# Down chains of a mixture-of-experts layer inside the attention loop: six of twelve chains moved, their low half over 192 columns

## What was changed

- Two down chains each stand behind the odd gate and up chunk of iterations 3, 4 and 5 (n = 0 to 5); n = 6 and 7 go between the last transposes, and n = 8 to 11 follow.
- The low-part matmuls of a down chain take 192 columns in place of 256.
- The bank pairs of the gate and up chunks 8 to 11 are now 1, 0, 0, 1 (`pair_of`), and the waits of chunks and chains follow the new order: down n = 0, 2, 4, 6 waits until `hidden` of chunk 6, 8, 10, 11 is done.
- On VectorE, from iteration 4 on, `gated` and `hidden` of the odd chunk and two `combine` stand ahead of `row_max`; the combines of 6 to 11 remain at the end. The wait for the router's weights moves to the first chain that needs them.
- On ScalarE the copy of the attention's output moves from the end of iterations 1, 3, 5 to the head of iterations 2, 4, 6.

```diff
+        def pair_of(c):
+            return GU0 + 2 * ([0, 1] * 4 + [1, 0, 0, 1])[c]
...
 # gate_up
-                if c >= 2:
+                if c == 8 or c == 10:
+                    wait(pe, S["hts"], g, HC, c)
+                elif c == 9 or c == 11:
+                    wait(pe, S["comb"], g, CS, c - 7)
+                elif c >= 2:
                     wait(pe, S["hts"], g, HC, c - 1)
...
-                    dst = bank(GU0 + 2 * (c % 2) + up, 128, TOK)
+                    dst = bank(pair_of(c) + up, 128, TOK)
...
 # down
-                if n in (0, 2):
-                    wait(pe, S["hts"], g, HC, HC - 1 + n // 2)
+                if n % 2 == 0 and n < 8:
+                    wait(pe, S["hts"], g, HC, (7, 9, 11, 12)[n // 2])
...
-                if n >= 4:
+                if n >= 8:
                     wait(pe, S["comb"], g, CS, n - 3)
...
-                    cols = 2 * D if hs is h_hi else 256
+                    cols = 2 * D if hs is h_hi else D
...
 # step, TensorE
                     if ffn:
-                        gate_up(g + -1, 2 * k, attn) if k < PH else down(g + -1, 0)
-                        if k == PH:
-                            down(g + -1, 1)
+                        gate_up(g + -1, 2 * k, attn) if k < PH else down(g + -1, 6)
                     if attn and k >= 1:
                         transpose_p(g, 2 * k - 1)
                     if ffn:
-                        gate_up(g + -1, 2 * k + 1, attn) if k < PH else down(g + -1, 2)
-                        if k == PH:
-                            down(g + -1, 3)
+                        gate_up(g + -1, 2 * k + 1, attn) if k < PH else down(g + -1, 7)
+                        if 3 <= k < PH:
+                            down(g + -1, 2 * k - 6)
+                            down(g + -1, 2 * k - 5)
...
                 if ffn:
-                    for n in range(4, CS):
+                    for n in range(8, CS):
                         down(g + -1, n)
...
 # step, ScalarE
+                    if attn and k in (2, 4, 6):
+                        out_features(g, k - 2)
                     if attn and k >= 1:
                         copy_pT(g, 2 * k - 2)
...
-                    if attn and k in (1, 3, 5):
-                        out_features(g, k - 1)
...
 # combine, VectorE
                 if n == 0:
+                    wait(dve, S["st_out"], g, 16 * OUT_MOVES, 0)
+                if n == NT:
                     wait(dve, S["cws"], g, 1, 1)
-                    wait(dve, S["st_out"], g, 16 * OUT_MOVES, 0)
...
 # step, VectorE
-                    if attn and k < PH:
+                    if attn and k < 4:
                         row_max(g, k)
                     if ffn and k >= 1:
                         gated(g + -1, 2 * k - 1)
                         hidden(g + -1, 2 * k - 1)
+                    if ffn and k >= 4:
+                        combine(g + -1, 2 * k - 8)
+                        combine(g + -1, 2 * k - 7)
+                    if attn and 4 <= k < PH:
+                        row_max(g, k)
...
                 if ffn:
-                    for n in range(4):
+                    for n in (6, 7):
                         combine(g + -1, n)
                 if attn:
                     out_features(g, OC - 1)
                 if nxt:
                     features_low(xT, (1, 2), S["xev_a"], g + 1, S["xev_d"])
-                if ffn:
-                    for n in range(4, 7):
-                        combine(g + -1, n)
                 if nxt2:
                     score_stats(g + 2)
                 if ffn:
-                    for n in range(7, 10):
+                    for n in (8, 9):
                         combine(g + -1, n)
                 if nxt2:
                     score_dots(g + 2)
                 if ffn:
-                    for n in range(10, CS):
+                    for n in (10, 11):
                         combine(g + -1, n)
```

More of the change, by code:

```diff
@@ L636, in tanh_gate @@
                     wait(act, S["h_los"], g, HC, c - 3)
-                af(th[:, c % 4, :], bank(GU0 + 2 * (c % 2), 128, TOK), ACT.Tanh, scale=0.5).then_inc(S["tanhs"], 1)
+                af(th[:, c % 4, :], bank(pair_of(c), 128, TOK), ACT.Tanh, scale=0.5).then_inc(S["tanhs"], 1)
             def high_hidden(g, c):
@@ L868, in gated @@
                 t = th[:, c % 4, :]
-                v.scalar_tensor_tensor(out=t, in0=t, scalar=1.0, in1=bank(GU0 + 2 * (c % 2), 128, TOK), op0=ALU.add,
+                v.scalar_tensor_tensor(out=t, in0=t, scalar=1.0, in1=bank(pair_of(c), 128, TOK), op0=ALU.add,
                                        op1=ALU.mult).then_inc(S["silus"], 1)
@@ L875, in hidden @@
                 v.scalar_tensor_tensor(out=th[:, c % 4, :], in0=th[:, c % 4, :], scalar=0.5,
-                                       in1=bank(GU0 + 2 * (c % 2) + 1, 128, TOK),
+                                       in1=bank(pair_of(c) + 1, 128, TOK),
                                        op0=ALU.mult, op1=ALU.mult).then_inc(S["hts"], 1)
```

## The computation

```python
def _L0_attn_ref(x, w_qkv, w_out, b_out):      # 12 heads of 64, D = 192
    qkv = jnp.einsum('bnd,de->bne', x, w_qkv)
    ...
    attn = jax.nn.softmax(dots, axis=-1)
    out = jnp.einsum('bhnm,bhmd->bhnd', attn, v)
    return jnp.einsum('bne,ed->bnd', out, w_out) + b_out

def _expert(x, gw, uw, dw):                    # 192 -> 384 -> 192
    return jax.nn.silu(x @ gw) * (x @ uw) @ dw
shared_out = _expert(x, shared_gate, shared_up, shared_down)
routing_probs = jax.nn.sigmoid(x @ router_w + routing_bias)
scores, indices = jax.lax.top_k(routing_probs, 2)   # of 3 experts
...
h = h_kept
h = h + attn(_layernorm(h))
h = h + shared_out + sum_e combine_w[e] * expert_e(_layernorm(h))
```

## The kernel as it stood

| | |
|---|---|
| time, median of 3 | 2239.57 us (2239.53 to 2240.86) |
| the profiled execution: its own time, its span | 2239.39 us, 2237.6 us |
| PE busy, of the span | 2171.4 us (97%), 18560 matmuls |
| DVE busy | 1676.1 us (75%) |
| ACT busy | 1321.1 us (59%) |
| POOL busy | 781.5 us (35%) |
| mean granted TensorE clock | 0.988 |
| PE's share of the chain that ended last | 95% |
| of it the gate and up products (L485), the down chains (L503) | 27%, 15% |

### Its profile

How to read it: one execution, slowest core, us unless ns; L and a number is a source line. 1 busy time by engine, 2 the same in 40 slices (tenths; PEclk the granted TensorE clock), 3 DMA queues, 4 the chain that set the end, 5 groups by cost and what they waited for, 6 DMA issues and landing times.

```text
span 2237.6 us, 59539 instructions
## 1 busy us (share of the span) xinstructions
PE 2171.4 (97%) x18560; PEld 2072.3 (93%) x18560; DVE 1676.1 (75%) x5336; ACT 1321.1 (59%) x5147; POOL 781.5 (35%) x1179
## 2 busy tenths in 40 slices
PE   3799999999999999999999999999999999999997
PEld 3699999999999999999999999999999999999997
DVE  5587777787777777777777777777777777777765
ACT  4466555666555666555666555666555676555662
POOL 3133333433333333333333333333323333323323
PEclk9699999999999999999999999999999999999998
DMA  7011111001111011110011110011110011110000
GB/s 187 11 28 37 36 36 31 14 26 36 36 36 31 10 31 36 36 35 25 16 31 36 36 35 26 14 31 36 36 33 22 20 32 36 36 32 22 16 21 10
DMA packets 60803, 72.25 MB, mean 32 GB/s; under 512 B 14820, under 2 KB 46820, under 8 KB 60760
## 3 DMA queue, kind: packets, MB, share of 16 engines
q1 hardware_dynamic: 51544, 63.02, 10.4%
q0 software_dynamic: 9216, 8.69, 1.6%
HBM read 28.78 MB, written 8.55 MB: 17 GB/s over the span
## 4 chain that ended last, share of the span: by engine, by line
PE 95%; issue 1%; DMA 1%; ACT 1%; DVE 1%; POOL 0%; SPq 0%; POOLq 0%; DVEq 0%; ACTq 0%
PE ps L485 27%; PE ps L503 15%; PE ps L413 14%; PE ps L516 8%; PE ps L416 8%; PE ps L436 7%; PE ps L444 7%; PE ps L461 7%; PE ps L376 2%; PE ps L358 1%; DMA h<-in_x_dram,idx 1%; DMA qk<-in_L_ffn_router_w_dram 1%; ACT p L623 1%; PE ps L368 0%; POOL h L1115 0%
## 5 line engine op out<-in xcount | busy, mean ns | idle before, releaser
L1174 POOL TENSOR_TENSOR h_lo<-th,h_hi 128x348 fp32r<-128x348 f32 x384 | 356.5, 946 | 460.9 <-ACT h_hi L642 459.9
L623 ACT ACTIVATE p<-ps,nmx 87x87 f32<-87x87 f32 x1536 | 489.4, 337 | 12.5 <-DVE nmx L853 11.2
L485 PE MATMUL ps<-yT,w_hi 128*128 128x348 f32 x1536 | 495.5, 323 | 0.0
L485 PE MATMUL ps<-yT,w_rest 128*128 128x348 f32 x1536 | 369.6, 322 | 0.0
L503 PE MATMUL ps<-w_down,h_hi 128*116 128x384 f32 x1152 | 331.3, 343 | 0.0
L623 ACT ACTIVATION_READ_ACCUMULATOR p<-ps,nmx 87x1 f32 x1536 | 322.1, 210 | 0.0
L485 PEld LDWEIGHTS ps<-yT,w_hi 128*128 128x128 f32 x1536 | 291.7, 190 | 0.0
L1115 POOL DMA_INDIRECT h<-in_x_dram,idx x96 | 126.3, 1316 | 468.4 <-issue 435.6
L485 PE MATMUL ps<-yT,w_lo 128*128 128x348 f32 x768 | 277.0, 361 | 6.3 <-DVE th L875 4.4
L485 PEld LDWEIGHTS ps<-yT,w_rest 128*128 128x128 f32 x1536 | 269.5, 188 | 0.0
L503 PE MATMUL ps<-w_down,h_lo 128*116 128x256 f32 x1152 | 260.8, 281 | 0.0
(11 more groups left out here) (127 smaller groups left out, 4529.0 us busy)
## 6 DMA issues: line engine op xcount, KB each, us to landing
v<-vt SPq DMA_DIRECT2D x64, 240.0 KB
xt<-in_x_dram SPq DMA_DIRECT2D x32, 336.0 KB
v<-vt SPq DMA_DIRECT2D x64, 144.0 KB
out_dram<-acc SPq DMA_DIRECT2D x32, 252.0 KB
v<-vt SPq DMA_DIRECT2D x64, 48.0 KB
v<-vt SPq DMA_DIRECT2D x64, 39.0 KB
v<-vt SPq DMA_DIRECT2D x64, 30.0 KB
h<-in_x_dram,idx POOLq DMA_INDIRECT x96, 4.0
```

The source lines that it names most:

```text
L485: last = mm(dst, w[:, c0:c0 + 128], yT[:, xk, :], start=(k == 0), stop=(k == 4))
L623: af(p[:, u % 2, b, :], ps[0:KEEP, u % 2, b * KEEP:(b + 1) * KEEP], ACT.Exp, scale=-1.0, bias=nmx[:, u // 2 % 2, u % 2, b:b + 1], accum_ou ...
L1174: q.tensor_tensor(h_lo[:, c, :], th[:, c % 4, :], h_hi[:, c, :].bitcast(F32), ALU.subtract).then_inc(S["h_los"], 1)
```

## A guess before measuring

TensorE was taken to bound the kernel, busy for 97% of the span. 2239.6 - 24 (narrower low part) + 18 (new waits) = about 2234, stated as 2232 us since waits may be partly smaller; range 2212 to 2305.

## Timing with the edit

| | before | after |
|---|---|---|
| time, median | 2240.22 us (2239.53 to 2241.18, 4 runs) | 2255.81 us (2253.61 to 2257.37, 4 runs) |
| span of the profiled execution | 2237.6 us | 2251.8 us |
| length of a steady step, from the traces | 67.13 us | 67.54 us |

What follows compares the result with a forecast made beforehand.

Steps and rivals of the forecast that it cites:

- the narrower low part: Down chains' low matmuls, 192 columns for 256: starts 98 ns apart instead of 119, some 21 ns on each of 1152, 24 us saved.
- new waits: First moved chain waits for `hidden` of the even chunk, about 0.2 us late, three iterations of 31 steps: about 18 us.
- the two sums on VectorE: VectorE's combines in the iterations with moved chains: they fit into the time the two chains add ahead of the next scores.
- floor of 98 ns: Least distance between low matmul starts, taken from six transposes with 128 weight columns that stream only 116 columns.
- The way to the other side: Low matmuls: fp32r under 256 columns may run at 162 ns, 43 ns more on 1152; about 2305 us. Chance of slower: 0.35.
- no idle time in a step: TensorE in a steady step: almost no idle time, so moving six down chains into iterations 3 to 5 removes nothing by itself.

## Looking back

### Why the prediction was wrong

It forecast 2232 us and a faster kernel, as a difference of two small terms: the narrower low part of the down weights (192 columns in place of 256) should save 24 us, and new waits should cost 18 us. The kernel took 2255.8 us in place of 2240.2, 15.6 us more. Both terms were of the right kind and both were mis-sized, in the same direction: the waits cost 29 us, and the width saved 12.7 us where it was changed alone.

**The main cause: TensorE waits three times in a step for VectorE.** The change puts two down chains behind the odd gate and up chunk of three iterations, and the first of the two writes the bank pair that `hidden` of the even chunk still reads. The prediction named this wait and read 0.2 us for it from iteration 4 of the kernel before, where `hidden` ended at 1832.26 us and TensorE went on at 1832.13. After the change the weight loads of the chains waited 93 times, three in each of 31 steps. From the distances on TensorE the waits cost 0.29, 0.36 and 0.29 us in iterations 3, 4 and 5: from the start of the odd chunk to the end of its two chains it is 3.75, 3.82 and 3.75 us, against 3.46 in iteration 3 of a kernel in which VectorE did `hidden` earlier and the wait was gone. That is 0.94 us in a step, 29 us in 31 steps, not 18. Two things were missing. The chain starts 0.22 us late in iteration 3, about what was read; but after the wait the second weight load has not run ahead, and the second matmul starts 0.27 us after the first instead of 0.20. And in iteration 4 the two sums on VectorE, which the prediction took to fit into the time before the next scores, held the row maximum back by 0.09 us. The move alone, at 256 columns, made the kernel 31.4 us slower. With only the product with v put ahead of the two chains, so that `hidden` is done when they start, the changed kernel took 2235.1 us, 20.7 us less.

**The narrower low part saved half of what was forecast.** The prediction took a floor of 98 ns between the starts of two low matmuls and so 21 ns for each of 1152, 0.063 us in a chain of three low and three high ones. The low ones gained more: over the whole traces they keep 93 ns to the next start, where they kept 118. The weight loads on the two sides of a narrow matmul now start 98 to 101 ns apart. The Trainium skill, in "TensorE: Matmul & The Clock Gate", section "LDWEIGHTS (loading the stationary operand)", gives a load P / 1.2 ns for P columns, which for 116 columns is an estimate of 97 ns. By that rule, the trace agrees. What the prediction left out is that the high matmuls beside them became slower: the three of a steady chain keep 0.55 us where they kept 0.51, and their mean was 354 ns in place of 343 with the width changed alone. So a steady chain fell from 0.88 to 0.83 us, 0.05 and not 0.063, which would be 19 us over all chains. The rest went to other work: with the width changed alone the last of the twelve chains waits about 0.10 us in each step for a sum on VectorE, and that kernel took 2226.75 us, 12.7 us less than before.

The floor of 98 ns fits the distance of the weight loads, but partly by luck. The prediction read it from six transposes that start 98 ns apart, and took this for the load of their 128 weight columns. But they are fp32 and stream 116 columns, which is 0.84 ns per column, just the pace of the output projection (162 ns for 192 columns). So that distance needs no weight load to explain it.

**The sum.** The step took 66.68 us with the width changed alone and 67.54 us after the whole change, 0.86 us more, beside 0.94 us of waits; the last chain's 0.10 us, which the changed kernel does not lose, is of the size of the difference. In time, 2240.2 - 12.7 + 29 makes 2256.5 us, beside a measured 2255.8; that this is so close is in part chance, as two steps of each trace vary by some us with a late gather and the clock behind it.

**The way to the other side that the prediction named did not happen.** It feared that fp32r would lose its rate under 256 columns, 162 ns between starts. They are 86 to 92 ns apart. The kernel became slower by the term that the prediction had in its own sum. The measured time lies inside the stated range of 2212 to 2305 us, but the upper end of that range was worked out for this way, so it lies there partly by luck. The margin was thin: a gain of 6 us was the difference of two terms of about 20, each read from a distance of 0.02 to 0.2 us that recurs 93 or 1152 times.

**What was right.** TensorE had no idle time in a step that the move could fill, so moving the chains brought nothing by itself. In iteration 3 the pair cost 1.68 us once its wait was gone, within 0.02 us of two steady chains. With the waits of all three iterations gone, the two chains standing behind the product with v, the step was still 0.26 us longer than with the width changed alone.

### What to carry to other kernels

Where an engine is busy without a gap, moving its work cannot save time; it can only meet operands or buffers that are not ready yet, so look at what each moved piece needs and when that ends, and put it behind a neighbour that needs nothing new (here a 0.76 us product ahead of two chains was worth 20.7 us). A wait on TensorE can cost more than the gap between its two events: here a chain started 0.22 us late, and its second matmul lost 0.07 us more. A short run of matmuls between other kinds costs more than the same run beside its like: a pair of chains took 1.84 us between the product with v and the scores, against 1.66 for two steady ones. Moving the releaser earlier on a loaded engine can shift the wait: `hidden` ahead of the normalising on VectorE came 0.3 us earlier in one iteration and removed its wait, but made the other two longer, 7 us more in all.

### What the runs showed of the hardware

- fp32r matmuls of 192 columns are not slower than those of 256: 93 ns from a start to the next against 118 ns, means 255 ns against 281 ns. The kernel with this width alone is 0.56% faster.
- Making a short matmul shorter slowed the long ones beside it: the 384-column matmuls went from a mean of 343 ns to 354 ns, and three of them in a chain keep 0.55 us where they kept 0.51. That the weight loads around the short ones are the reason is likely, but it was not tested: the loads start 98 to 101 ns apart, against an estimate of 88 ns for streaming 192 columns, from the 348 columns of the gate and up products, whose starts lie 159 ns apart.
- In the changed kernel the idle time of the matmuls showed 0.4 us of waiting for `hidden` and that of the weight loads 34.3 us; by the distances between starts it was 29 us. Here the rows of PEld are those to read.
- In the six traces (before, after and the four experiments) TensorE waits twice for VectorE behind a late gather, with 2.4 to 2.7 us between two starts of its matmuls. Behind 8 of these 12 waits the granted clock falls to 0.50 (1.2 GHz) for a stretch, behind the two of the kernel before it does not. The changed kernel's long step with that stretch took 71.63 us, the one without it 69.95.
